# First stage of an attention and FFN kernel: tile transposes in mid-quarter, projection weights in halves, the shift's matmul behind the first half of the gate stage

**Profiler page.** The page is one execution under the profiler, slowest core; times in us unless marked ns, Lnnn a source line. Parts: engine busy times, 40 slices in busy tenths (PEclk is TensorE's granted clock), DMA queues, the critical chain, the costliest instruction groups (busy, mean ns, idle before and its releaser), DMA issues.

```text
span 3939.3 us, 62208 instructions; the slowest of 8 cores (3914.9 to 3939.3 us)
## 1 busy us (share of the span) xinstructions
PE 3811.4 (97%) x21634; PEld 1524.6 (39%) x21634; DVE 2799.6 (71%) x1912; ACT 2705.2 (69%) x2687; POOL 172.0 (4%) x338
## 2 busy tenths in 40 slices
PE   6999999999999999999999999999999989999998
PEld 3444444443333333333333333333333333333333
DVE  3444111148888888888888887888888878888882
ACT  2222111148888887788888886888888868888880
POOL 0000000000000000000000000000000000000000
PEclk9999999999999999999999999999999999999999
DMA  7333533356676667786666678766666668666666
GB/s 172 107 97 83 116 62 74 63 108 131 128 132 125 131 127 170 150 171 133 129 124 128 130 167 173 146 125 130 131 129 128 165 147 159 126 131 123 132 117 160
DMA packets 161772, 510.10 MB, mean 129 GB/s; under 512 B 15264, under 2 KB 64416, under 8 KB 120896
## 3 DMA queue, kind: packets, MB, share of 16 engines
q0 software_dynamic: 45744, 333.60, 48.7%
q1 hardware_dynamic: 115728, 172.53, 14.7%
HBM read 789.19 MB, written 50.33 MB: 213 GB/s over the span
## 4 chain that ended last, share of the span: by engine, by line
PE 90%; DMA 6%; DVE 2%; issue 1%; ACT 1%; SPq 0%; DVEq 0%; ACTq 0%; POOLq 0%
PE psF L1025 45%; PE pM L1188 11%; PE psV L1110 11%; PE psM L1093 8%; PE ppj L1147 7%; PE psF L1035 5%; DMA wb<-w3m 2%; DMA xt<-x 1%; DMA wb<-h1m 1%; PE psF L1052 1%; PE psF L1064 1%; DMA kb<-k_scr 1%; DMA vb<-v_scr 1%; ACT e L1288 1%; PE pstat L998 0%
## 5 line engine op out<-in xcount | busy, mean ns | idle before, releaser
L1466 DVE TENSOR_TENSOR acc<-acc,e 128x2048 f32<-128x2048 f32 x832 | 1905.0, 2290 | 137.3 <-ACT e L1293 82.1
L1288 ACT ACTIVATE e<-psM,biasb 128x1536 bf16<-128x1536 f32 x1024 | 1575.8, 1539 | 450.4 <-PE psL L1093 229.6
L1025 PE MATMUL psF<-xn_own,wb 128*128 128x512 bf16 x4096 | 974.7, 381 | 11.3 <-DMA wb<-h1m 11.3
L1025 PE MATMUL psF<-bufX,wb 128*128 128x512 bf16 x4096 | 970.7, 381 | 7.8 <-DMA wb<-h1m 7.8
L1025 PEld LDWEIGHTS psF<-xn_own,wb 128*128 128x128 bf16 x4096 | 362.1, 98 | 500.7 <-issue 132.2
L1025 PEld LDWEIGHTS psF<-bufX,wb 128*128 128x128 bf16 x4096 | 363.5, 98 | 497.1 <-issue 125.2
L1110 PE MATMUL psV<-e,vb 128*64 128x512 bf16 x4096 | 493.7, 384 | 0.7 <-DMA vb<-v_scr 0.7
L1188 PE MATMUL pM<-xn_own,wb 128*128 128x512 bf16 x2048 | 444.7, 381 | 0.5 <-DVE biasb L1410 0.5
L1093 PE MATMUL psM<-qb,kb 32*128 32x512 bf16 x3072 | 401.9, 386 | 16.4 <-ACT e L1288 7.4
L1293 ACT ACTIVATE e<-psR,biasb 128x512 bf16<-128x512 f32 x512 | 347.8, 679 | 0.1
L1293 ACT ACTIVATE e<-psL,biasb 128x512 bf16<-128x512 f32 x512 | 347.5, 679 | 0.1
(11 more groups left out here) (106 smaller groups left out, 2164.4 us busy)
## 6 DMA issues: line engine op xcount, KB each, us to landing
wb<-h1m POOLq DMA_DIRECT2D x128, 1024.0 KB, 10.0
wb<-h2m POOLq DMA_DIRECT2D x128, 1024.0 KB, 8.8
kb<-k_scr SPq DMA_DIRECT2D x128, 256.0 KB, 5.2
vb<-v_scr SPq DMA_DIRECT2D x128, 256.0 KB, 5.8
wb<-w3m POOLq DMA_DIRECT2D x32, 1024.0 KB, 10.0
xt<-x SPq DMA_DIRECT2D x32, 512.0 KB, 7.6
wb<-w12m POOLq DMA_DIRECT2D x16, 1024.0 KB, 10.7
a_scr<-astg SPq DMA_DIRECT2D x32, 384.0 KB, 10.5
```

What stands on the lines that cost most here:

```text
L1025: t = pe.matmul(pf, wbuf[slot][:, 128 * n:128 * (n + 1)], src_of(kind, c)[:, 512 * n:512 * (n + 1)], start=(n == 0), stop=(n == 31))
L1288: act.activation(eb[i % NE][:, 0:1536], psM, AF.Exp, bias=biasb[:, h:h + 1]).then_inc(s_exp, 1)
L1466: dve.tensor_add(acc, acc, ee).then_inc(s_add, 1)
```

**Old kernel.**

- time, median of 3 runs: 4342.98 us (3940.61 to 4468.53)
- the profiled execution, its own time: 3940.84 us
- span of its slowest core (cores: 3914.9 to 3939.3): 3939.3 us
- TensorE busy with matmuls: 3811.4 us, 97% of the span
- VectorE busy: 2799.6 us, 71%
- ScalarE busy: 2705.2 us, 69%
- first stage, to the first matmul of the gate stage: 391.01 us
- the same, 0 to 13 us: 16 DMA engines' busy share: 0.88
- 13 to 30 and 30 to 60 us: 1.01 and 0.99

**Computes.**

```python
xn = _layernorm(x, axis=-1)                       # x: (4, 4096, 1024)
q = xn @ Wq.T; k = xn @ Wk.T; v = xn @ Wv.T       # 1024 x 1024 weights, 32 heads of 32 for q and k
aw = softmax(q @ k, scaled)                       # per head
aw = aw[:, :, 0] - lam * aw[:, :, 1]
attn = rmsnorm(aw @ v) * g * (1 - LAMBDA_INIT)
h = silu(xn @ w1 * w1_s) * (xn @ w2 * w2_s)       # hidden 4096
h = gelu(h @ h1 * h1_s); h = gelu(h @ h2 * h2_s)
out = x + attn @ Wo.T + h @ w3 * w3_s
```

**Patch.** Four edits. The transposes of a tile move from behind the last group of a quarter to its middle (behind group 3 of 6, or 2 of 4). Wv, Wk and Wq are each loaded in two halves of 512 output channels (each DMA row is cut into four or eight pieces of 512 elements), with semaphores of their own, and the first block's second and third V groups are exchanged. The matmul of the shift is placed between the two halves of the gate stage's first step. The gate stage takes its second half of the tokens first.

```diff
@@ -548,7 +548,9 @@
 
     s_const = sem("s_const")
     s_cdma = sems("s_cdma", 4)
-    s_wq = sem("s_wq")
+    s_wv = sem("s_wv")
+    s_wk = sem("s_wk")
+    s_wq = sems("s_wq", 2)
     s_w = sems("s_w", 5)
     s_xt = sems("s_xt", 4)
     s_stg = sems("s_stg", 3)
@@ -617,6 +619,8 @@
 
     def proj_groups(b):
         v = [("v", tt, dh) for tt in range(4) for dh in range(2)]
+        if b == 0:
+            v[1], v[2] = v[2], v[1]
         k = [("k", g, 0) for g in range(8)]
         q = [("q", g, 0) for g in range(8)] if b < 4 else []
         return v + k + q if b == 0 else k + q + v
@@ -649,7 +653,7 @@
 
     def turn_after(b, n):
         every = len(proj_groups(b)) // 4
-        return n % every == every - 1
+        return n % every == every // 2 - 1
 
     def stat_order(b):
 
@@ -780,6 +784,10 @@
             else:
                 e.wait_ge(s_slab, slab_no[free[1:]])
 
+    def by_half(t, n, half):
+
+        return t.rearrange("p (c o) -> p c o", c=n)[:, :, 512 * half:512 * (half + 1)]
+
 
 
     def gpsimd_program(pool):
@@ -789,10 +797,14 @@
                            pattern=[[-1, 128]], channel_multiplier=1).then_inc(s_const, 1)
         pool.wait_ge(s_const, 2)
         pool.memset(epsb, EPS).then_inc(s_const, 1)
-        for n in range(4):
-            src = wv_d[n] if n < 2 else wk_d[n - 2]
-            pool.dma_start(wbuf[n], src).then_inc(s_w[n], 16)
-        pool.dma_start(bufX[:, 0:8192], wq_d).then_inc(s_wq, 16)
+        for src, first, early in ((wv_d, 0, s_wv), (wk_d, 2, s_wk)):
+            for half in range(2):
+                for n in range(2):
+                    pool.dma_start(by_half(wbuf[first + n], 4, half), by_half(src[n], 4, half)).then_inc(
+                        early if half == 0 else s_w[first + n], 16)
+        for half in range(2):
+            pool.dma_start(by_half(bufX[:, 0:8192], 8, half), by_half(wq_d, 8, half)).then_inc(
+                s_wq[half], 16)
         pool.wait_ge(s_const, 3)
         pool.memset(band, 0.0).then_inc(s_const, 1)
         pool.wait_ge(s_const, 4)
@@ -1125,14 +1137,18 @@
                     pe.wait_ge(s_vcopy, n_vcopy[i - 3])
                     pe.wait_ge(s_kqcopy, n_kqcopy[i - 3])
                 pe.wait_ge(s_tcopy, 4 * b + (a + 1 if kind == "v" else 4))
-                if b == 0 and kind == "v" and a == 0:
+                if b == 0 and (kind, a, dh) == ("v", 0, 0):
+                    pe.wait_ge(s_wv, 32)
+                elif b == 0 and (kind, a, dh) == ("v", 0, 1):
                     pe.wait_ge(s_w[0], 16)
                     pe.wait_ge(s_w[1], 16)
-                elif b == 0 and kind == "k" and a == 0:
+                elif b == 0 and (kind, a) == ("k", 0):
+                    pe.wait_ge(s_wk, 32)
+                elif b == 0 and (kind, a) == ("k", 4):
                     pe.wait_ge(s_w[2], 16)
                     pe.wait_ge(s_w[3], 16)
-                elif b == 0 and kind == "q" and a == 0:
-                    pe.wait_ge(s_wq, 16)
+                elif b == 0 and kind == "q" and a % 4 == 0:
+                    pe.wait_ge(s_wq[a // 4], 16)
                 for ic in range(8):
                     if kind == "v":
                         o = 1024 * (ic % 4) + 512 * dh
@@ -1157,30 +1173,31 @@
                 if done and n == len(proj_groups(b)) - 1:
                     for m in done[1 if len(done) == 3 else 0:]:
                         stat_pe(pe, b, m)
-        pe.wait_ge(s_diag, 1)
-        pe.wait_ge(s_max, len(max_no))
-        pe.wait_ge(s_const, 14)
-        pe.matmul(pstat[0][:, 0:16], ones16, diag16, start=True, stop=True).then_inc(s_biasp, 1)
         for ot in range(32):
             slot, landed = ring(4 + ot // 2, 5)
             if ot % 2 == 0:
                 pe.wait_ge(s_w[slot], landed)
-            for hf in range(2):
+            for at in range(2):
+                hf = 1 - at
+                if ot == 0 and at == 1:
+                    pe.wait_ge(s_diag, 1)
+                    pe.wait_ge(s_max, len(max_no))
+                    pe.wait_ge(s_const, 14)
+                    pe.matmul(pstat[0][:, 0:16], ones16, diag16, start=True, stop=True).then_inc(
+                        s_biasp, 1)
                 for which in range(2):
                     pp = pM[2 * hf + which]
                     if ot:
                         if which == 0:
-                            pe.wait_ge(s_silu, 2 * ot + hf - 1)
+                            pe.wait_ge(s_silu, 2 * ot + at - 1)
                         else:
-                            pe.wait_ge(s_gate, 2 * ot + hf - 1)
-                    elif hf == 0 and which == 0:
-                        pe.wait_ge(s_bias, 1)
+                            pe.wait_ge(s_gate, 2 * ot + at - 1)
+                    elif at == 0:
                         pe.wait_ge(s_tcopy, 32)
-                    elif hf == 0:
-                        pe.wait_ge(s_tcopy, 32)
-                    else:
                         pe.wait_ge(s_vcopy, n_vcopy[NPROJ])
                         pe.wait_ge(s_kqcopy, n_kqcopy[NPROJ])
+                    elif which == 0:
+                        pe.wait_ge(s_bias, 1)
                     for ic in range(8):
                         o = 2048 * (ot % 2) + 1024 * which + 128 * ic
                         for cc in range(2):
@@ -1255,10 +1272,11 @@
         act.activation(g128s, g128, AF.Copy, scale=ONE_M_LI).then_inc(s_gs, 1)
         act.wait_ge(s_cdma[0], 16)
         for ot in range(32):
-            for hf in range(2):
-                act.wait_ge(s_up, 4 * ot + 2 * hf + 1)
+            for at in range(2):
+                hf = 1 - at
+                act.wait_ge(s_up, 4 * ot + 2 * at + 1)
                 if ot:
-                    act.wait_ge(s_gate, 2 * ot + hf - 1)
+                    act.wait_ge(s_gate, 2 * ot + at - 1)
                 act.activation(t0b[hf], pM[2 * hf], AF.Silu, scale=s1s[:, ot:ot + 1]).then_inc(
                     s_silu, 1)
         wait_scratch(act)
@@ -1422,20 +1440,20 @@
         dve.wait_ge(s_proj, NPROJ)
         for ot in range(32):
             slot, _ = ring(ot, 3)
-            for hf in range(2):
-                dve.wait_ge(s_silu, 2 * ot + hf + 1)
-                dve.wait_ge(s_up, 4 * ot + 2 * hf + 2)
-                if hf == 0:
+            for at in range(2):
+                dve.wait_ge(s_silu, 2 * ot + at + 1)
+                dve.wait_ge(s_up, 4 * ot + 2 * at + 2)
+                if at == 0:
+                    if ot >= 3:
+                        dve.wait_ge(s_as[slot], 16 * (ot // 3))
+                    dve.scalar_tensor_tensor(astg[slot][:, 512:1536], pM[3], s2s[:, ot:ot + 1],
+                                             t0b[1], OP.mult, OP.mult).then_inc(s_gate, 1)
+                else:
                     dve.scalar_tensor_tensor(bufX[:, 512 * ot:512 * (ot + 1)], pM[1][:, 0:512],
                                              s2s[:, ot:ot + 1], t0b[0][:, 0:512], OP.mult, OP.mult)
-                    if ot >= 3:
-                        dve.wait_ge(s_as[slot], 16 * (ot // 3))
                     dve.scalar_tensor_tensor(astg[slot][:, 0:512], pM[1][:, 512:1024],
                                              s2s[:, ot:ot + 1], t0b[0][:, 512:1024], OP.mult,
                                              OP.mult).then_inc(s_gate, 1)
-                else:
-                    dve.scalar_tensor_tensor(astg[slot][:, 512:1536], pM[3], s2s[:, ot:ot + 1],
-                                             t0b[1], OP.mult, OP.mult).then_inc(s_gate, 1)
         wait_scratch(dve)
         for x in plan.dve:
             if x[0] == "A":
```

**Predicted.** TensorE, busy 97% of the span, was taken as the bound, so its idle time in the first stage counts whole. 24 + 12 + 5.5 + 2 - 6 = 37 us, from 3940.8 to about 3904 us, range 3886 to 3930.

**Outcome.** Change in run time: -0.42%.

| | before | after |
|---|---|---|
| median of 12 runs each | 3944.3 us | 3925.73 us |
| ratio to the kernel before, 95% interval | | 0.9958 (0.9948 to 0.9967) |
| first matmul of the second block, mean of cores | 87.5 us | 100.1 us |
| first matmul of the gate stage, mean of cores | 390.1 us | 369.5 us |

The change makes the kernel 0.42% faster, 16.6 us of 3944 (13 to 21), where 37 us were predicted. Runs in which some cores were granted a lower clock, among them most of the three timed ahead of the prediction, are left out of the ratio, and because cores 0 to 3 were slowed that way in the profiled execution of the changed kernel, its rows are read from cores 4 to 7; the table's "before" is the mean of all eight.

What follows compares the result with a forecast made beforehand.

Steps and rivals of the forecast that it cites:

- The step that failed: Start of the first block: TensorE waits 4.0 us for Wv; half the weights land earlier, the rest two groups later; 2 us gained.
- The rival: First block: short weight pieces at half pace end it 30 us later, boundary gain lost, about 3965 us; no separate chance.
- The 6 us given back: Last four blocks have only 3.6 us of cover; first block asks sooner for tiles over full DMA engines; 6 us lost.
- The boundary waits: Seven block boundaries: TensorE's 23.8 us of waits for ScalarE's copy of the fourth tile mostly hidden; 24 us gained.
- The slow matmuls behind the waits: Behind each of seven boundary waits, 24 matmuls take 7.03 us instead of 5.34, 1.7 us more; 12 us gained.
- The hand-over: Before the gate stage: the shift's chain costs TensorE 3.7 us and the next 8 matmuls run slowly; all 5.5 us gained.

**Why the prediction was wrong.**

The prediction was 37 us faster (3904 us, range 3886 to 3930); measured was a ratio of 0.9958, 16.6 us faster: inside the range, at less than half of the gain. The larger terms held; one term had the wrong sign.

- **Main cause of the outcome.** The moved transposes, the moved shift and the exchanged halves of the gate stage together shortened the stretch from the second block to the gate stage by 33 us (302.5 to 269.4). Loading the weights in halves of short pieces took about a third of it back in the first block (87.5 to 100.1 us): that edit alone, put into the kernel before, made the first block 11.3 us longer (87.5 to 98.8) and the kernel 0.48% slower (0.31 to 0.66).
- **The step that failed:** for Wv in halves the prediction said that half the weights should land earlier and the other half follow two groups later, and put 2 us of gain on it. Measured are 11.3 us of loss. The first half landed at 26.6 us on core 6, when the whole of Wv had landed before, the second at 36.5: with packets of 0.13 instead of 0.74 us on average, the tiles on the other queue got a larger share of the same engines (from 13 to 26 us the weights moved 0.99 MB instead of 1.62, the tiles 1.77 instead of 0.82), and the sixth tile's statistics ran at 24.9 us instead of 33.7, ahead of need. The loss itself came later: the software queue was done at 76.3 us instead of 64.5, the ninth tile, behind V's store on the other queue, had its statistics at 78.0 us instead of 70.3, and VectorE, which works in order, let TensorE stand for 11.7 us. V's later end was not the reason: on a core of the kernel before, V's store went out as late as in the changed one (51.4 us), its ninth tile came at 72.9 us and its second block at 88.7; over six versions of the kernel (the two, three with the halves put back or laid out anew, and the kernel before with the halves alone) the tile's time goes with the end of the software queue, though how the one holds up the other is not shown engine by engine. With each half laid out as one long row the halves landed at 18.1 and 26.5 us, the queue was done at 64.2, the ninth tile came at 71.7 and the second block at 92.4 instead of 100.1.
- **The rival was named and mis-sized.** As the way to a slower kernel the prediction took short pieces at half the pace, 30 us on the first block and the boundaries' gain lost. (The 30 us are 640 packets at the queue's mean of 0.74 us; by bytes, with 6.3 of the 7.47 MB, the weights' packets come to some 38.) Packet time rose by 18%, the block grew by 12.6 us, and the boundaries kept their gain. The prediction left this out of the sum; the sum should have carried a part of it.
- **The 6 us given back** for tiles asked for sooner in the first block and for short cover in the last four blocks. On top of the halves the early transposes cost the first block 1.3 us, and 4.8 if the first boundary's wait of 3.45 us, which they took away, is counted among the waits; the last four blocks cost 0.9 us. That is 5.7: a right size. With whole weights the same move made the first block 4.5 us longer (92.5 against 88.0), or 8 counted in that way.
- **The boundary waits,** 24 us expected. They fell from 23.8 to 0.9 us: right.
- **The slow matmuls behind the waits,** 12 us expected, as seven times 1.7. Six waits and not seven had slow matmuls behind them, and the 24 matmuls behind these lost 1.3 to 3.0 us each, 11.8 in all: the sum is right partly by luck. The clock granted from 90 to 350 us rose from 0.95 to 1.00. On core 6 the stretch from the second block's first matmul to the gate's fell from 303.2 to 269.4 us; of these 33.8 the six waits inside it are 19.5 and the delay from the last projection matmul to the gate's first 3.1 (4.1 to 1.0), which leaves some 11 for the matmuls.
- **The hand-over,** 5.5 us expected. The delay ahead of the gate fell by 3.1 us, the first matmuls are no longer slow (32 take 7.07 us, 1.8 for 8, where 8 took 3.57), and the shift's matmul now costs 0.8 us between the halves: about 4 us, near enough. No run has the moved shift or the exchanged halves alone.

Put together, waits, slow matmuls and hand-over less the halves and the give-back: 23.8 + 11 + 4 - 11.3 - 5.7 = 22 us, of which about 1 lies behind the gate's start; up to there the kernel gained 20.6 us.

On the failed step: the Trainium skill, "DMA: Bandwidth & Descriptors", section "Queues, rings and completion order", says that a DMA engine takes turns between the queue rows that have work for it, a packet at a time; by that page a packet is several descriptors, so the profile's packets need not be the same unit. The trace agrees in direction: from 13 to 26 us the two queues moved 229 and 232 packets before, one for one, and 995 and 479 after, two for one, so that the tiles' part of the bytes rose from a third to nearly two thirds. Its section "Why small descriptors are slow (HBM only)" puts a fixed cost of about three cycles on a packet; for the pieces of 1 KB written here that would be an estimate of 3 in 32, some 9%, where the runs show 18% more packet time, and the measurement decides.

With the weights whole again and the first block's transposes late, everything else as changed, the gate stage began 30.4 us earlier than before and the ratio was 0.9921 (0.9893 to 0.9949), a gain of 20 to 42 us about 31. The prediction's terms for the parts that this run keeps, 24 + 12 + 5.5 less 5.2 for the first boundary, are 36 us, inside that range, though the stage itself gained 30.4. What lies behind the gate's start took 3524 to 3565 us on single cores in these kernels, with means from 3536 to 3548, so differences of a few us between the stage's gain and the total (20.6 against 16.6 for the change) stay unexplained here and are no larger than that scatter.

**What to carry to other kernels.**

Where DMA engines are full, cutting a transfer to get its first part sooner also cuts its rows: ask how long a contiguous piece stays, and lay the data out so that a part is still one long row. Ask also what else the first consumer waits for: with long rows the first half landed 8 us sooner than the second, and the fourth tile still set the start. A transfer's share against others on the same engines moved with its packets here, so a change to one queue has to be priced on the loads of the other queue as well, and on what waits there until the first queue is done. A wait of 3.5 to 3.9 us at six boundaries was worth half as much again as it lasted, because the matmuls behind it ran slowly; one of 0.9 us cost only itself.

**What the runs showed of the hardware.**

Cutting the software queue's packets from 0.74 us to 0.13 us on average (960 to 6544 packets for the same 7.47 MB) raised their packet time by 18%, and with long rows it came back to 35.4% of the 16 engines against 34.3. In the same stretch the tiles on the hardware queue were served 4 to 9 us earlier on core 6, without any change to their own transfers, and the queue's last transfer landed 12 us later (76.3 against 64.5 us). The end of that queue did not fill the engines: their mean busy share from 68 to 76 us was 0.41, and why the last transfers took so long on engines that were partly idle stays open.
